# Context transposed once and kept in DRAM, bias rows moved from matrix products to additions, key pieces split from a whole fp32 copy

## The diff under test

The context of a batch is transposed raw for layer 0, stored to DRAM in that form (`scr_ctxt`) and loaded from there for layer 1, where the T pieces fall away (but for batch 0). For layer 0 GpSimd multiplies the transposed context by the rows' inverse deviations, which go through DRAM to be spread over the partitions; the mean is folded into the key and value weights once (piece C). The bias rows of WO are added by GpSimd to the residual, not by a matrix product, and the setup products of LN shifts give way to scale and bias in the ScalarE copies of XT and HT. Of a key or query piece ScalarE makes one fp32 copy, which frees the bank; GpSimd takes the high part of it, VectorE the rest and the middle, GpSimd the low part. The tables of units are new; `STEPS` is empty, so that every piece is done in one unit.

```diff
+AT = {
+    0: {5: ("C",), 16: ("XT",), 19: ("Q",),
+        **tiles_at("T", 0, 1, 2, 3, 4, 6, 8), **k_at(11, 13, 15, 17, 21, 24, 27, 29),
+        **tiles_at("V", 31, 34, 37, 40, 43, 46, 47)},
+    1: {5: ("WO", 0), 7: ("WO", 1), 16: ("XT",), 24: ("Q",),
+        **tiles_at("T", 4, 6, 8, 10, 11, 12, 13), **k_at(15, 18, 20, 21, 26, 28, 30, 31),
+        **tiles_at("V", 33, 37, 39, 41, 44, 47, 34)},
+    2: {5: ("WO", 0), 7: ("WO", 1), 16: ("XT",), 19: ("Q",),
...
+    3: {4: ("XT",), 5: ("WO", 0), 6: ("WO", 1), 10: ("HT",), 15: ("Q",), **k_at(1, 3, 8, 13, 17, 21, 28, 29),
+        **tiles_at("FC", 12, 19, 26, 33), **tiles_at("V", 24, 31, 37, 39, 47, 50, 34), **tiles_at("PJ", 42, 45)},
+    14: {5: ("WO", 0), 7: ("WO", 1), 15: ("XT",), 20: ("Q",), **k_at(11, 13, 17, 18, 24, 26, 28, 29),
+         **tiles_at("V", 31, 34, 37, 40, 43, 46, 47)},
...
+    scr_rstd = nc.dram_tensor("scr_rstd", [S], F32, kind="Internal").ap()
+    scr_ctxt = nc.dram_tensor("scr_ctxt", [B, P, NT, CH, P], F32, kind="Internal").ap()
...
-        bias_row = sb("bias_row", [1, 2, D])
+        out_bias = sb("out_bias", [P, 2, D])
+        mean_mat = sb("mean_mat", [P, P])
...
+        ctxs = ctxn[:, :, :].rearrange("p j (c s) -> p j c s", c=CH)
+        rstd_bc = g_t[:, :, :].rearrange("p f t -> p (f t)")[:, 0:S]
...
+            def store_turned(blk, k):
+
+                js, cs = turned_part(k)
+                hold(sp, misc_saved, blk.misc(("T", NT // 2)) + 1)
+                sp.dma_start(scr_ctxt[blk.prep_b][:, js, :, cs], ctxt[:, js, :, cs]).then_inc(turned_out, 16)
+
+            def load_turned(blk, blk_b, k):
+
+                js, cs = turned_part(k)
+                if k == 0 and blk.n0 == 2:
+                    hold(sp, turned_out, 16 * (CTX_PARTS + 1) * blk.prep_b)
+                    hold(sp, ctx_scaled, 7 * blk.prep_b)
+                if k == 0 and blk.n0 == 14:
+                    hold(sp, misc_ready, blk.misc0)
+                sp.dma_start(ctxt[:, js, :, cs], scr_ctxt[blk_b][:, js, :, cs]).then_inc(turned_in, 16)
+
+            def store_rstd(b):
+
+                hold(sp, ctx_rstd, b + 1)
+                with nc.allow_non_contiguous_dma(reason="a vector from columns"):
+                    sp.dma_start(scr_rstd[0:FULL].rearrange("(j p) -> p j", p=P), rstd[:, 0:NT - 1]
+                                 ).then_inc(rstd_out, 16)
+                    sp.dma_start(scr_rstd[FULL:S].unsqueeze(1), rstd[0:LAST, NT - 1:NT]).then_inc(rstd_out, 16)
+
+            def spread_rstd(b):
+
+                hold(sp, rstd_out, 32 * b)
+                sp.dma_start(rstd_bc, scr_rstd.unsqueeze(0).broadcast_to([P, S])).then_inc(rstd_in, 16)
+
...
+                    if blk.n0 in (0, 2) and piece == ("T", NT // 2):
+                        for k in range(CTX_PARTS + 1):
+                            store_turned(blk, k)
...
-                        if blk.post == 1 and piece[1] == NG:
-
-                            hold(sp, y_out, 16 * (blk.post_b + 1))
-                        maxima_move(blk, piece[1])
...
+                        if blk.n0 == 2 and u == TURNED_LOAD_AT + CTX_STEP * k:
+                            hold(sp, scores_ready, 104 * n + 2 * u)
+                            load_turned(blk, blk.prep_b - 1, k)
+                    if loads_ctx(blk) and u == UNITS - 5:
+                        store_rstd(next_prep_b(blk))
+                    if loads_ctx(blk) and u == UNITS - 1:
+                        hold(sp, misc_ready, blk.pieces_through(UNITS - 2))
+                        hold(sp, ctx_scaled, 7 * (next_prep_b(blk) - 1))
+                        spread_rstd(next_prep_b(blk))
...
-        def ctx_apply(engine, blk, js):
-
-            if js[0] == 0:
-                hold(engine, ctx_rstd, blk.prep_b + 1)
-            for j in js:
-                engine.tensor_scalar(ctxn[:, j, :], ctxn[:, j, :], mv[:, j, 0:1], rstd[:, j:j + 1],
-                                     ALU.subtract, ALU.mult).then_inc(ctx_normed, 1)
...
             def split_low(blk, piece):
                 o = split_no(piece)
                 s, (ps, left) = blk.split(o), split_space(blk, o)
                 w = chunk_cols(piece[2]) if piece[0] == "K" else 512
+                if blk.attends:
+                    pool.wait_ge(misc_saved, blk.misc(piece) + 1)
+                    pool.wait_ge(parts_out[blk.split_buffer(o)], 16 * blk.split_uses(o))
+                    pool.tensor_copy(ps[:, 0, 0:w], left[:, 0:w]).then_inc(high_ready, 1)
                 pool.wait_ge(mid_ready, s + 1)
                 pool.tensor_tensor(ps[:, 2, 0:w], left[:, 0:w], ps[:, 1, 0:w], ALU.subtract
...
+            def scale_turned(blk, k):
+
+                if k == 0:
+                    pool.wait_ge(rstd_in, 16 * blk.prep_b)
+                pool.wait_ge(misc_saved, blk.misc(("T", k)) + 1)
+                js = slice(2 * k, min(2 * k + 2, NT))
+                nj, w = js.stop - js.start, P if k < NT // 2 else LAST
+                pool.tensor_tensor(ctxs[:, js, :, 0:w], ctxt[:, js, :, 0:w],
+                                   rstd_bc[:, P * js.start:P * js.start + w * nj].rearrange(
+                                       "p (j s) -> p j s", j=nj).unsqueeze(2).broadcast_to([P, nj, CH, w]),
+                                   ALU.mult).then_inc(ctx_scaled, 1)
+
+            def bias_x(blk):
+
+                pool.wait_ge(misc_ready, blk.misc(("XT",)) + 1)
+                xs = xin[1 - blk.par]
+                pool.tensor_tensor(xs[:, :, :], xs[:, :, :],
+                                   out_bias[:, 0, :].unsqueeze(1).broadcast_to([P, TT, D]), ALU.add
+                                   ).then_inc(x_biased, 1)
+
...
+                elif kind in ("K", "Q") and blk.attends:
+                    o = split_no(piece)
+                    _, left = split_space(blk, o)
+                    act.wait_ge(low_ready, blk.split(o) - 1)
+                    if kind == "K":
+                        w = chunk_cols(piece[2])
+                        ins = act.activation(left[:, 0:w], res[:, 0:w], ACT.Identity,
+                                             bias=kbias[blk.prep][:, piece[1]:piece[1] + 1])
...
+                    if kind == "XT" and blk.prep == 0:
+                        act.activation(dst[:, :, :].rearrange("p c t -> p (c t)"), res, ACT.Copy
+                                       ).then_inc(misc_saved, 1)
+                    else:
+                        weight, shift = (c_w1, c_b1) if kind == "XT" else (c_w2, c_b2)
+                        for c in range(CH):
+                            ins = act.activation(dst[:, c, :], res[:, T * c:T * c + T], ACT.Identity,
+                                                 bias=shift[:, c:c + 1], scale=weight[:, c:c + 1])
+                        ins.then_inc(misc_saved, 1)
                 elif kind == "FC":
...
-            def read_shifts(res):
+            def read_rows(res):
 
...
-                dve.tensor_copy(bias_row[:, 0, :], res[0:1, 0:D])
-                dve.tensor_tensor(bias_row[:, 1, :], res[0:1, D:2 * D], hid[0:1, 0, :], ALU.add
-                                  ).then_inc(misc_saved, 1)
-
-            def fold_second():
-
-                for c in range(CH):
-                    dve.tensor_scalar(wq[1][:, c, :], wq[1][:, c, :], c_w1[:, c:c + 1], scale, ALU.mult, ALU.mult
-                                      ).then_inc(folded, 1)
-                    dve.tensor_scalar(wfc[:, c, :], wfc[:, c, :], c_w2[:, c:c + 1], None, ALU.mult
...
+                elif kind == "C":
+                    dve.wait_ge(misc_ready, m + 1)
+                    for k, w in enumerate((wk[0], wv[0])):
+                        for c in range(CH):
+                            ins = dve.tensor_tensor(w[:, c, :], w[:, c, :], res[:, D * k:D * k + D], ALU.subtract)
+                    ins.then_inc(misc_saved, 1)
+                elif kind in ("K", "Q") and blk.attends:
+                    o = split_no(piece)
+                    s, (ps, left) = blk.split(o), split_space(blk, o)
+                    w = chunk_cols(piece[2]) if kind == "K" else 512
+                    dve.wait_ge(high_ready, s + 1)
+                    dve.tensor_tensor(left[:, 0:w], left[:, 0:w], ps[:, 0, 0:w], ALU.subtract).then_inc(rest_ready, 1)
+                    dve.wait_ge(rest_ready, s - 8)
...
-                for w, shift, col, nm in ((wq[1], c_b1, 0, CH), (wfc, c_b2, CH, FT)):
-                    for m in range(nm):
-                        for c in range(CH):
-                            ins = mm(res[:, col + m:col + m + 1], w[:, c, P * m:P * m + P], shift[:, c:c + 1],
...
-                    if blk.prep == 0:
-                        pe.wait_ge(ctx_normed, NT * blk.prep_b + js[-1] + 1)
+                    if blk.n0 < 0:
+                        pe.wait_ge(ctx_normed, js[-1] + 1)
                     elif k == 0:
-                        pe.wait_ge(ctx_in, 16 * (CTX_PARTS + 1) * (blk.n + 2))
...
```

(72 more changed lines are left out.)

225 lines of the change are left out of this document (132 added, 93 removed), and 9 rows, old and new, of tables (PREP0_AT, PREP0_FIRST_AT, PREP1_AT).

## The program it belongs to

```python
# layer 0: the context is normalized, the queries are not
a = layer_norm(ctx, gamma, beta)
Q, K, V = x @ Wq.T, a @ Wk.T, a @ Wv.T            # 16 heads of 16
x = x + tanh(gate) * (softmax(Q @ K.T / 4 + mask) @ V @ Wo.T)
# layer 1: the queries are normalized, the raw context is used
q = layer_norm(x, ln1_w, ln1_b) @ q_w + q_b
k, v = ctx @ k_w + k_b, ctx @ v_w + v_b
h = x + softmax(q @ k.T / 4 + mask) @ v @ cproj_w + cproj_b
out = h + gelu(layer_norm(h, ln2_w, ln2_b) @ fc_w + fc_b) @ proj_w + proj_b
```

## Where the time went without the edit

| what | value |
|---|---|
| time, median of 3 (lowest to highest) | 1915.98 us (1906.23 to 1916.17) |
| the profiled execution's own time / its span | 1905.82 us / 1904.0 us |
| mean granted TensorE clock | 0.98 of full speed |
| TensorE matmul busy | 1791.4 us (94%) |
| VectorE busy | 1321.4 us (69%) |
| ScalarE busy | 1247.9 us (66%) |
| GpSimd busy | 466.3 us (24%) |
| DMA moved | 179.10 MB, mean 94 GB/s |
| chain that ended last, by engine | TensorE 74%, VectorE 12%, ScalarE 4%, DMA 3%, GpSimd 2% |

### One profiled run, no edit

How to read it: one execution, slowest core, us unless ns; L and a number is a source line. 1 busy time by engine, 2 the same in 40 slices (tenths; PEclk the granted TensorE clock), 3 DMA queues, 4 the chain that set the end, 5 groups by cost and what they waited for, 6 DMA issues and landing times.

```text
span 1904.0 us, 82610 instructions
## 1 busy us (share of the span) xinstructions
PE 1791.4 (94%) x37060; PEld 1159.8 (61%) x37060; DVE 1321.4 (69%) x2293; ACT 1247.9 (66%) x2271; POOL 466.3 (24%) x505
## 2 busy tenths in 40 slices
PE   6789999999999999999899998999999999999996
PEld 5346656665766657666576665766566655766653
DVE  4677777767677776777667677676767767677752
ACT  3157767676577765777667676677666766576783
POOL 3041014104241043311432024310334104211030
PEclk8699999999999999999999999999999999999998
DMA  7615353353314343253432534235242353314200
GB/s 192 152 42 129 89 140 73 84 138 96 101 50 110 102 118 79 65 127 86 114 97 63 128 91 115 67 84 138 73 119 51 87 128 97 100 42 115 65 3 12
DMA packets 149814, 179.10 MB, mean 94 GB/s; under 512 B 35924, under 2 KB 113789, under 8 KB 149461
## 3 DMA queue, kind: packets, MB, share of 16 engines
q1 hardware_dynamic: 147125, 170.73, 34.4%
q10 hardware_dynamic: 2144, 2.90, 0.6%
q0 software_dynamic: 192, 0.20, 0.1%
HBM read 125.33 MB, written 48.16 MB: 91 GB/s over the span
## 4 chain that ended last, share of the span: by engine, by line
PE 74%; DVE 12%; ACT 4%; DMA 3%; POOL 2%; issue 2%; SPq 2%; ACTq 0%; POOLq 0%
PE p_misc L1209 24%; PE p_mx L1209 15%; PE p_sc L1209 15%; PE p_acc L1262 15%; DVE maxes L939 6%; PE p_misc L1283 3%; DVE rest L1027 2%; ACT parts L781 2%; DMA scr_max<-max_rows 2%; DVE parts L1038 1%; ACT z L814 1%; DMA scr_k<-parts 1%; POOL ctxn L637 1%; DVE st L981 1%; PE p_mx L1199 1%
## 5 line engine op out<-in xcount | busy, mean ns | idle before, releaser
L939 DVE TENSOR_REDUCE maxes<-p_mx 128x1 f32<-128x802 f32 x1024 | 983.3, 984 | 276.0 <-PE p_mx L1209 272.3
L836 ACT ACTIVATE prob<-p_sc 128x512 f32<-128x512 f32 (+1 forms) x1664 | 961.1, 598 | 236.7 <-PE p_sc L1209 214.8
L1209 PE MATMUL p_sc<-qst,kst 100*32 100x256 bf16 x13056 | 710.4, 274 | 11.0 <-DMA qst<-scr_max 7.0
L1209 PE MATMUL p_mx<-kst,qst 97*32 97x401 bf16 x8192 | 582.0, 341 | 26.6 <-DVE maxes L939 25.2
L1209 PEld LDWEIGHTS p_sc<-qst,kst 100*32 100x32 bf16 x13056 | 404.7, 97 | 274.6 <-ACT prob L836 70.1
L1262 PE MATMUL p_acc<-prob,vals 128*17 128x256 f32 x6656 | 544.0, 382 | 0.3 <-ACT prob L836 0.3
L1209 PEld LDWEIGHTS p_mx<-kst,qst 97*32 97x32 bf16 x8192 | 241.1, 96 | 63.2 <-DVE maxes L939 54.1
L670 POOL TENSOR_TENSOR parts<-rest,parts 128x512 bf16<-128x512 f32 (+1 forms) x141 | 137.6, 976 | 550.6 <-DVE parts L1038 550.6
L1262 PEld LDWEIGHTS p_acc<-prob,vals 128*17 128x17 f32 x6656 | 197.3, 97 | 107.0 <-issue 65.0
L1209 PE MATMUL p_misc<-ctxt,wk 128*32 128x512 f32 (+1 forms) x1952 | 190.9, 502 | 8.4 <-ACT z L814 7.3
L1209 PE MATMUL p_misc<-wv,ctxt 128*32 128x256 f32 (+1 forms) x3060 | 192.3, 379 | 0.0
(11 more groups left out here) (161 smaller groups left out, 1099.9 us busy)
## 6 DMA issues: line engine op xcount, KB each, us to landing
kst<-scr_k SPq DMA_DIRECT2D x384, 200.1 KB
scr_k<-parts SPq DMA_DIRECT2D x95, 384.0 KB, 3.2
ctxn<-in_ctx_dram SPq DMA_DIRECT2D x64, 384.0 KB
qst<-scr_q SPq DMA_DIRECT2D x378, 32.0 KB, 2.9
scr_q<-parts SPq DMA_DIRECT2D x15, 384.0 KB, 2.9
xin<-in_x_dram SPq DMA_DIRECT2D x8, 256.0 KB, 2.8
out_dram<-y SPq DMA_DIRECT2D x8, 256.0 KB, 2.0
scr_k<-parts SPq DMA_DIRECT2D x31, 48.8 KB, 2.5
```

Source lines behind the costliest of these rows:

```text
L836: act.activation(prob[0:rows, u % 2, 2 * half:2 * half + 2, :].rearrange("p h t -> p (h t)"), p_sc[0:rows, half, :], ACT.Exp).then_inc(exp ...
L939: dve.tensor_reduce(maxes[:, c:c + 1], p_mx[:, c % 2, :, 0:CW], AX.XY, ALU.max).then_inc(chunk_done, 1)
L1209: ins = mm(into[r0:r1, :], weights[:, r0:r1], moving, start=start, stop=stop)
```

## Expected

TensorE was taken to bound the kernel: 1915.98 us, less 65 us taken from TensorE and its waits, plus 5 us for new waits, gives about 1855 us, 8 times in 10 between 1828 and 1890.

## On the chip

Slower: a run takes 0.58% more time than it did.

The changed kernel took 1921.88 us (median of 20 runs, 1915.02 to 1934.33) beside 1912.04 us for the kernel before (20 runs, 1905.74 to 1919.92): a ratio of 1.0058 with a 95% interval of 1.0043 to 1.0072.

A forecast was written before the change was run, and what follows sets the result against it.

The forecast's parts named there:

- sum of 65 us: On TensorE: about 30 us transposes, 20 us bias products, 5 us setup columns against some 2 us for piece C, 12 us bank wait.
- 5 us for new waits: Allowance for waits the change adds, taken off the predicted gain: 5 us.
- TensorE sets the pace, so work taken from it comes off almost one for one: TensorE matmuls busy 94% of the span and 74% of the last-ending chain, so removed work should shorten the time almost equally.
- Transposes, bias rows and setup columns: TensorE work removed: seven of sixteen context transpositions about 30 us, bias-row products about 20 us, LN-shift setup columns about 5 us.
- The wait of 17.8 us for the bank of the key pieces: TensorE waited 17.8 us on bank p_misc, held for VectorE; one ScalarE copy now frees it, counted as 12 us.
- each engine's room: Added work lies beside the path: GpSimd, busy 24%, has room for copies, scalings and bias additions; DMA link far from full.
- strongest case for the other side: 4-byte stores before the maxima's move cost 10 us in seven blocks, VectorE stalls 0.2 us on 135 pieces: 1930 us; slower 0.05.
- VectorE waits for GpSimd's copy, but a unit later: In splitting key or query pieces, VectorE now waits for GpSimd's copy, but a unit later; counted as beside the path.

## Looking back

### Why the prediction was wrong

The forecast was 1855 us, from a sum of 65 us taken from TensorE and its waits and 5 us for new waits. The kernel came out at 1921.88 us, 0.6% slower than before. The main cause is the term of 5 us: the new waits and what follows from them cost about 96 us. With two edits, one a store in rows and the other the order in which SyncE's queue sends its transfers, the same kernel (called the corrected kernel here) took 1829.86 us, a ratio of 0.9558 to the kernel before where the change as it stands has 1.0058.

- **"TensorE sets the pace, so work taken from it comes off almost one for one": right.** With both stalls removed the kernel is 4.4% faster, TensorE's busy time is down from 1791.4 to 1720.2 us, and the chain that ended last is 73% TensorE again. With the bias products put back there as dead work (a row of zeros), the kernel took 1854.08 us, some 25 us more, against the 20 us that their rows showed. This one term was measured by itself; the others were not.
- **The sum of 65 us: too small, but of the right kind.** Transposes, bias rows and setup columns went as counted (the main form of the transposes from 61.3 to 35.0 us; all their forms together, less the mean's products, 54 us less in the corrected kernel beside 53 counted). The wait of 17.8 us for the bank of the key pieces went too. Net of everything the corrected kernel gains about 0.0442 x 1912 = 85 us. In its trace TensorE is busy 71.2 us less than before and idle 10.8 us less. Of the 17 us of busy time beyond the removed forms, a mean granted clock of 0.984 in place of 0.980 accounts for some 7 us (an estimate, 0.004 x 1791.4); the rest was not traced to a cause.
- **"I take off 5 us for new waits": the step that failed.** The prediction looked at each engine's room (GpSimd 24% busy, DMA far from full) and not at the order in which one queue sends things, nor at what a 6 KB store in 4-byte pieces does to the engines. In place of 5 us the two new stalls cost about 96 us. Even the corrected kernel keeps new waits of TensorE of over 5 us: 11.8 us for the first keys and 8.8 us for the bank behind the maxima's piece.
- **First cost, about 38 us: the store of the inverse deviations in 1601 pieces of 4 bytes, side by side in DRAM.** About 5 us after it, TensorE, ScalarE and VectorE stand still (3.21, 3.58 and 5.12 us in the block shown), and over the 10 us that begin within the stop TensorE's granted clock is 0.63 and then 0.69 of full speed, by halves. Stored as 128 rows of 52 bytes, the kernel took 1887.04 us. Added alone to the kernel before, with nobody to read it, the store made 1949.31 us out of 1915.39. The prediction did name this store in its strongest case for the other side, as a delay of the maxima of 10 us in each of seven blocks, with a chance of 5% for slower. The maxima are late (their two hops 5.05 us apart in place of 1.29 us), but that is not the whole of it: three engines stand that do not wait for the maxima, while the DMA share is 0.01. The time given there does not follow from its own terms either: 7 x 10 us and 135 x 0.2 us are 97 us, which would make about 1948 us and not 1930.
- **Second cost, about 45 us: the maxima queue behind larger work.** TensorE needs the maxima of a group four units after they are ready, with two hops through DRAM between. The change put the store of the turned context one unit ahead of their move. Its tables also put a key piece one unit ahead of the maxima in 14 of 16 blocks, where the kernel before had none, and VectorE splits a key piece a unit later than before; so the in-order queue waits for GpSimd's low part just when the maxima are ready. Which of these two does more was not separated. With the order turned round the kernel took 1878.94 us; with the context store alone moved 1909.35 us, with the key pieces alone 1895.74 us. TensorE's wait for maxima, 7.0 us before, was 50.9 us in the changed kernel and is 2.8 us with both corrections.
- **"VectorE waits for GpSimd's copy, but a unit later": right.** VectorE's wait for that copy came to 22.0 us in all and is 24.5 us in the corrected kernel, where the copy's share of the chain that ended last is 0%. But "a unit later" was also when the key piece reached the queue, and there it met the maxima; the prediction saw the first and not the second.

The Trainium skill, "DMA: Bandwidth & Descriptors", section "Anatomy of one DMA — SWDGE (gpsimd) path", says that DMA engines do not wait on semaphores and that a wait takes place on the sequencer that issues the DMA. That section describes transfers issued by GpSimd; those here are issued by SyncE, and the traces agree: the move of the maxima, ready at 605.2 us, was issued at 606.76, after the queue had waited for the key piece's low part.

The same page's section "Specifications" says that a transfer under 512 bytes makes the DMA engine read, modify and write. No run here shows whether it does so. Size is not enough to explain the stop: pieces of 4 bytes that land 512 bytes apart cost nothing (1913.81 us beside 1914.34), and rows of 52 bytes show no stop either.

### What to carry to other kernels

Before giving room on a link or an engine away, look at what the same in-order queue has to send next: a small transfer on the critical path should be issued ahead of a large one, and ahead of anything for which the queue itself must wait (about 45 us here). A vector that lies across partitions was better stored as one row for each partition, and picked apart with a stride by the engine that reads it, than written to DRAM in 4-byte pieces side by side (about 38 us here). And when a large change moves the time little, correct the new stalls one at a time before giving up the change: here 4.4% lay behind two of them.

### What the runs showed of the hardware that was not expected

- 1601 writes of 4 bytes side by side in DRAM stopped three engines at once, for 3 to 5 us in the block shown, about 5 us after their issue, when their data had moved already. Six such stores added to the kernel before cost 34 us (1949.31 us beside 1915.39 us). The same pieces 512 bytes apart in DRAM (1913.81 us), or loads of as many pieces 1024 bytes apart (1910.06 us), cost nothing beside 1914.34 us. What holds the engines stays open.
- After such a stop, with TensorE idle for 3.21 us, its granted clock was 0.63 and 0.69 in the two windows of 5 us from 545 us on, and a value piece took 3.23 us in place of 1.92 us. So part of a stall's price is paid after it, as busy time. Not every stop did this: in the kernel before with the store added, the clock stayed at 1.00 behind two of the six, where TensorE's longest idle times were 1.86 and 1.61 us.
